# Retention rounds: GpSimd adds the absolute weights of two rounds, and TensorE sums the pair

## The edit

GpSimd gets a new task after each odd round: it adds the four heads' absolute values of the even round to those of the odd round, in place in the odd round's buffers (`add_pairs`), and counts them in a new semaphore, `paired`. TensorE's `norm` runs once per pair, at the end of the next even round, and reads the odd buffers alone. ScalarE's odd rounds wait for the sums of the pair before; its even rounds wait, head by head, for GpSimd's adds of the pair before. GpSimd's other tasks are the same, each now tied to a round. A semaphore, `w4_in`, is merged into `edges_in`, which also gets its count.

```diff
+            def add_pairs(b, r):
+                for j in range(PER_GROUP):
+                    pool.wait_ge(absolute, b * UNITS + r * PER_GROUP + (j + 1))
+                    pool.tensor_tensor(a_slots[1][:, j, :], a_slots[1][:, j, :], a_slots[0][:, j, :], ALU.add).then_inc(paired, 1)
+
+            def beside(b, r, attend, head, tail):
+                if r == 2 and tail:
                     divide(b - 1, 3)
                     scale_rows(b - 1, 2)
-                if head:
+                if r == 6 and head:
                     rotate_add(b + 1, 0, 0)
+                if r == 10:
+                    if head:
+                        rotate_add(b + 1, 0, 1)
+                    if attend:
+                        divide(b, 0)
+                    if tail:
+                        scale_rows(b - 1, 3)
+                    if head:
+                        part_rest(b + 1, 0, 0)
+                if r == 12 and head:
                     part_rest(b + 1, 0, 1)
...
+            def retention(b, attend, head, tail):
+                for r in range(ROUNDS):
+                    if attend and r % 2:
+                        add_pairs(b, r)
+                    beside(b, r, attend, head, tail)
...
             def norm(b, r):
                 ps, a = divmod(r, BLOCKS)
-                if a == 0:
+                if a == 1:
                     since(pe, sum_step, b * (4 * PASSES) + (4 * ps - 3))
-                pe.wait_ge(absolute, b * UNITS + (r + 1) * PER_GROUP)
+                pe.wait_ge(paired, b * (UNITS // 2) + (r // 2 + 1) * PER_GROUP)
                 for j in range(PER_GROUP):
                     last = pe.matmul(banks[ROWS * j:ROWS * (j + 1), 5, :], ones[:, 0:ROWS],
-                                     a_slots[r % 2][:, j, :], start=(a == 0), stop=(a == BLOCKS - 1))
+                                     a_slots[1][:, j, :], start=(a == 1), stop=(a == BLOCKS - 1))
                 last.then_inc(norms, 1)
...
-                    if attend and r:
+                    if attend and r and r % 2 == 0:
                         norm(b, r - 1)
...
                             act.wait_ge(masked, b * UNITS + (u + 1))
-                            since(act, norms, b * ROUNDS + (r - 1))
+                            if r % 2:
+                                since(act, norms, b * (ROUNDS // 2) + r // 2)
+                            else:
+                                since(act, paired, b * (UNITS // 2) + (r // 2 - 1) * PER_GROUP + j + 1)
                             act.activation(a_slots[r % 2][:, j, :], p_slots[r % 2][:, j, :], ACT.Abs).then_inc(absolute, 1)
...
             def take_sums(m, p):
                 g, qh = divmod(p, HALVES)
-                dve.wait_ge(norms, m * ROUNDS + (p + 1) * BLOCKS)
+                dve.wait_ge(norms, m * (ROUNDS // 2) + (p + 1) * (BLOCKS // 2))
```

More of the change, by code:

```diff
@@ L251, in build @@
         absolute = sem("absolute")
+        paired = sem("paired")
         norms = sem("norms")
@@ L382, in build @@
         vecB = sem("vecB")
-        w4_in = sem("w4_in")
         x3_in = [sem("x3_in_even"), sem("x3_in_odd")]
@@ L738, in _ @@
             sp.wait_ge(rec_out, 32 * IMAGES)
-            sp.dma_start(rlast, src_dram[LAST_SRC:LAST_SRC + 1, :].broadcast_to([P, VALS])).then_inc(w4_in, 16)
-            sp.dma_start(select_in, t_in["select12"]).then_inc(w4_in, 16)
+            sp.dma_start(rlast, src_dram[LAST_SRC:LAST_SRC + 1, :].broadcast_to([P, VALS])).then_inc(edges_in, 16)
+            sp.dma_start(select_in, t_in["select12"]).then_inc(edges_in, 16)
             def store_experts(b):
@@ L809, in scale_rows @@
                 pool.tensor_tensor(o_sb[:, p, :], o_sb[:, p, :], spread_sb[:, p % 2, :], ALU.mult).then_inc(hn_scaled, 1)
-            def retention(b, attend, head, tail):
-                if tail:
+            def add_pairs(b, r):
[4 more added lines that the diff above has]
+                if r == 2 and tail:
@@ L813, in retention @@
                     divide(b - 1, 3)
                     scale_rows(b - 1, 2)
-                if head:
+                if r == 6 and head:
                     rotate_add(b + 1, 0, 0)
[L817 to L824, removed]
-                    part_rest(b + 1, 0, 1)
@@ L832, in retention @@
+                if r == 12 and head:
+                    part_rest(b + 1, 0, 1)
+                if r == 18:
+                    if head:
+                        rotate_add(b + 1, 1, 0)
+                    if attend:
+                        divide(b, 1)
+                        scale_rows(b, 0)
+                if r == 22 and head:
                     rotate_add(b + 1, 1, 1)
                     part_rest(b + 1, 1, 0)
[L834 to L838, removed]
+                if r == 26:
+                    if head:
+                        part_rest(b + 1, 1, 1)
+                    if attend:
+                        divide(b, 2)
+                        scale_rows(b, 1)
@@ L2387, in _ @@
             dve.wait_ge(bound_step, 5)
-            dve.wait_ge(w4_in, 16 * 2)
+            dve.wait_ge(edges_in, 32 + 16 * 2)
             def leaky(out, z):
```

## What the kernel has to compute

```python
# per image, 8 heads, L = 1024 positions
qk = jnp.einsum('bhqd,bhkd->bhqk', qr, kr) * mask[None]
den = jnp.clip(jnp.abs(qk).sum(-1, keepdims=True), 1.0, 50000.0)
qk = qk / den
out = jnp.einsum('bhqk,bhkd->bhqd', qk, vr)
# then a norm of each head's rows, GELU, the product with Wo
```

## Baseline

| what | value |
|---|---|
| time, median of 3 runs | 4477.29 us (4473.71 to 4477.4) |
| profiled execution | 4476.03 us, span 4474.2 us |
| granted TensorE clock, mean | 0.81 of full speed |
| busy in the span | TensorE 3118.8 us, VectorE 2726.3, ScalarE 1704.8, GpSimd 1459.0 |
| mask products into the first spilled set (L1990) | first start 145.7 us, last start 1232.1 us |
| TensorE clock in 563 to 700 us | 0.94 of full speed |

### One profiled run, no edit

The page is one execution under the profiler, slowest core; times in us unless marked ns, Lnnn a source line. Parts: engine busy times, 40 slices in busy tenths (PEclk is TensorE's granted clock), DMA queues, the critical chain, the costliest instruction groups (busy, mean ns, idle before and its releaser), DMA issues.

```text
span 4474.2 us, 50142 instructions
## 1 busy us (share of the span) xinstructions
PE 3118.8 (70%) x13837; PEld 1493.0 (33%) x13839; DVE 2726.3 (61%) x3869; ACT 1704.8 (38%) x3327; POOL 1459.0 (33%) x1280
## 2 busy tenths in 40 slices
PE   1898898889856637660566677757877878766648
PEld 0222222222213226650344444413433334333322
DVE  2677787778737779999455555403443434544467
ACT  0587787778846525540333433321111111000000
POOL 0111121111003459990322111054435344455500
PEclk9999999999966669995666666678988889888778
DMA  6544324442211137670111001011101100000014
GB/s 209 137 128 119 82 79 118 132 118 51 77 58 64 68 106 230 205 215 15 33 33 31 24 24 34 26 38 23 24 21 22 26 17 17 12 3 4 4 47 178
DMA packets 247333, 319.22 MB, mean 71 GB/s; under 512 B 52300, under 2 KB 183436, under 8 KB 246680
## 3 DMA queue, kind: packets, MB, share of 16 engines
q1 hardware_dynamic: 217496, 296.77, 21.8%
q0 software_dynamic: 29696, 20.97, 2.8%
HBM read 170.95 MB, written 146.67 MB: 71 GB/s over the span
## 4 chain that ended last, share of the span: by engine, by line
PE 27%; another core or an unknown queue 16%; DVE 10%; issue 10%; POOL 5%; ACT 2%; DMA 1%; DVEq 0%; SPq 0%; POOLq 0%; ACTq 0%
PE banks L1388 10%; POOL arena L874 4%; PE banks L1266 3%; PE banks L1379 2%; PE banks L1328 2%; PE banks L1373 2%; PE banks L1279 1%; DVE arena L2054 1%; DVE arena L2331 1%; DVE mx L2333 1%; DVE arena L2340 1%; PE banks L1234 1%; PE banks L1313 1%; DVE arena L2283 1%
## 5 line engine op out<-in xcount | busy, mean ns | idle before, releaser
L1388 PE MATMUL banks<-arena 128*128 128x512 f32 (+1 forms) x1920 | 802.8, 567 | 197.7 <-DVE arena L2433 133.5
L2433 DVE TENSOR_TENSOR arena<-arena,banks 128x1280 f32<-128x1280 f32 x320 | 465.4, 1485 | 664.5 <-remote 459.6
L1388 PEld LDWEIGHTS banks<-arena 128*128 128x128 f32 x1920 | 393.1, 207 | 667.8 <-issue 508.3
L1990 DVE TENSOR_TENSOR keys<-banks,arena 128x512 f32<-128x512 f32 x512 | 317.8, 683 | 115.0 <-PE banks L959 75.1
L783 POOL TENSOR_TENSOR pool_spare<-pool_spare 128x1 f32<-128x1 f32 x54 | 14.8, 274 | 1099.6 <-DVE edges_now L2398 655.7
L1990 DVE TENSOR_TENSOR arena<-banks,arena 128x512 f32<-128x512 f32 x512 | 318.1, 682 | 89.8 <-PE banks L959 67.7
L906 POOL DMA_INDIRECT arena<-src_dram,edges_now x336 | 318.2, 947 | 105.8 <-issue 105.8
L906 POOL DMA_INDIRECT arena<-dst_dram,edges_now x336 | 317.8, 946 | 102.5 <-issue 102.5
L874 POOL TENSOR_TENSOR arena<-arena 128x256 f32<-128x256 f32 x144 | 338.2, 2382 | 20.9 <-ACT arena L1700 19.6
L1567 ACT ACTIVATE arena<-arena 128x512 f32<-128x512 f32 x512 | 285.7, 618 | 150.0 <-PE banks L982 79.6
L2235 DVE TENSOR_TENSOR keys<-keys 128x2048 f32<-128x2048 f32 x132 | 340.2, 2617 | 2.3
(11 more groups left out here) (391 smaller groups left out, 5768.4 us busy)
## 6 DMA issues: line engine op xcount, KB each, us to landing
sorted_dram<-zeros SPq DMA_DIRECT2D x8, 8192.0 KB, 27.2
arena<-in_w SPq DMA_DIRECT2D x150, 384.0 KB, 4.0
arena<-parts_dram SPq DMA_DIRECT2D x192, 128.0 KB, 4.8
experts_dram<-keys SPq DMA_DIRECT2D x64, 256.0 KB
keys<-experts_dram SPq DMA_DIRECT2D x8, 2048.0 KB, 8.4
parts_dram<-nodes SPq DMA_DIRECT2D x16, 768.0 KB, 3.3
slot_out_dram<-arena SPq DMA_DIRECT2D x40, 256.0 KB, 4.4
arena<-sorted_dram SPq DMA_DIRECT2D x150, 64.0 KB, 3.3
```

The lines of the kernel that those rows point to most:

```text
L1388: last = pe.matmul(banks[:, bank, 0:part.shape[1]], ohl[:, s, t, :], part, start=False, stop=False, skip_group_check=True)
L1990: dve.tensor_tensor(p_slots[r % 2][:, j, :], banks[:, j, :], table[:, PER_GROUP * g + j, at:at + HALF], ALU.mult).then_inc(masked, 1)
L2433: dve.tensor_tensor(rh[:, t % RH], oha[:, s, t:t + 1, :].broadcast_to([P, VALS, NB]), vals[:, t, :].unsqueeze(2).broadcast_to([P, VALS, NB ...
```

## Timing with the edit

The kernel now needs 3.4% more time.

The changed kernel takes 4627.15 us (median of 8 runs, 4618.9 to 4641.74) against 4477.35 us before: a ratio of 1.0338, with a 95% interval from 1.0322 to 1.0354. It is slower by 3.4%, about 150 us.

A forecast was written before the change was run, and what follows sets the result against it. The prediction took the ring of ScalarE, GpSimd and TensorE as the bound: 16 x 6.9 = 110, + 18 + 4 + 10 + 4 = 146 us per image against 136.6, eight times +9.5, so 4555 us, 8 in 10 between 4490 and 4640.

The forecast's parts named there:

- the sum: Retention stage, per image: 16 x 6.9 = 110, + 18 + 4 + 10 = 142, and 4: 146 us against 136.6.
- Halving the row sums saves at most 124 us: TensorE, retention stage: dropping every second group of row sums saves 15.5 us per image, 124 us over eight images.
- The ring takes 6.9 us per pair: ScalarE, GpSimd, TensorE: 0.55 absolute value + 5.1 adds + 0.97 row sums + some 0.3 signals, against 7.36 now.
- The inversions and GpSimd's own work lengthen the ring: After even rounds: ScalarE's four inversions add some 18 us per image, GpSimd's products and subtractions about 10.
- the 18: ScalarE: inversions of 4.9 us, four per image, cost some 18 us beyond the row sums' 0.97 that each hides.
- the 10 us for GpSimd's own work: GpSimd's products and subtractions, 1.28 us and more each, delay the adds behind inversions by about 10 us per image.
- Plain rounds still gain, and the other work in them costs little: Retention stage: plain rounds gain 0.45 us per pair, 7 us per image; other work costs 4 and 4 us.
- ScalarE's smaller work: ScalarE's work after even rounds other than the inversions, put at 4 us per image.
- VectorE's and TensorE's long rounds: Retention stage: long rounds of these two engines, put at 4 us per image.
- One image takes 136.6 us now: Retention stage before the change: the base of 136.6 us per image, from which the forecast loss of 9.5 was taken.
- The strongest way to the other side: ScalarE's and GpSimd's extra work overlaps the ring's waits; half of 124 us stays, 4415 us; faster by over 0.2%: 0.12.

## Looking back

### Why the prediction was right on the side and short on the size

The forecast was 4555 us, in a range from 4490 to 4640, and slower; 4627 us came, so the loss was about twice what the sum had.

The main cause of the loss is the ring that the change closes between three engines: ScalarE may write the odd rounds' buffers only when TensorE has summed the pair before, TensorE sums only when GpSimd has made four adds, and GpSimd adds only what ScalarE has written. With nine one-column adds in place of each full one, which keep the ring as long (5.16 us for four heads) and leave VectorE undisturbed, the kernel was still 3.07% slower than before, against 3.38% for the change itself. With the full adds made beside the sums, TensorE not waiting for them, the loss was gone (ratio 1.0008).

An image is 16 pairs of rounds. Four of them stand behind an inversion of the sums on ScalarE, twelve don't; the times below are averages over images 1 to 6.

- *Halving the row sums saves at most 124 us.* Right: with the even rounds alone summed and no adds, the kernel took 4358.84 us, 2.5% or some 113 us less than before.
- *The ring takes 6.9 us per pair.* Right for the shortest turns: where GpSimd had nothing else to do, sets of adds followed one another at 6.88 and 7.37 us. The second is no shorter than two plain rounds of the kernel before, which took 7.36.
- *The inversions and GpSimd's own work lengthen the ring.* Right in sum, and partly by luck. Four pairs behind inversions were forecast at 4 x 6.9 + 18 + 10 = 55.6 us per image; they took 54.1, against 37.8 before. At one of them TensorE waited 9.39 us for the adds where it had waited 2.70 us for ScalarE. But the 18 doesn't follow from its own figures: four inversions of 4.9 us, each less the 0.97 us of row sums that it hides, are 15.7. And of the 10 us for GpSimd's own work only 5.0 came back in these pairs when that work was put behind the adds. The four are not alike either: the one behind the last inversion grew by 0.5 us.
- *Plain rounds still gain, and the other work in them costs little: 4 us per image for ScalarE's smaller work and 4 for VectorE's and TensorE's long rounds.* This is the step that failed. Twelve pairs at 6.9 us and those 8 make 90.8 us; they took 105.5, more than the 103.1 of before. So 22.7 us came on top of the ring where the sum had 8. That was too little even for the kernel before, where the same pairs took 14.8 us more than 12 x 7.36. In eleven of them nearly all of the gain is gone: they took 90.5 us before, 79.9 without adds and 88.8 after. The ring alone eats most of it: with the nine one-column adds, which keep the ring's length and leave VectorE alone, they took 87.3. In the twelfth, in which VectorE rounds the image before for its convolution, the slowing of VectorE by the adds counts: 12.6 us before, 16.7 after, 11.5 with the one-column adds.
- *One image takes 136.6 us now.* This base was an average with the shorter first and last image in it. Images 1 to 6 took 140.9 us before and 159.6 after, 18.7 more, where the forecast had 9.5. The low base hid part of the miss: the sum's 146 us against 140.9 would have made eight times 5.1, a forecast of about 4518 us. That the time came inside the range owes something to this.
- *What the sum left out.* The adds slow VectorE. With full adds that TensorE didn't wait for, VectorE's busy time per image rose from 108.6 to 125.0 us, and the whole gain of the halved row sums, 2.5%, was gone. In the changed kernel TensorE waited for VectorE's mask products for 78.4 of 800 us, and for 31.7 with the one-column adds; but then it waited longer for GpSimd's adds, 116.5 us instead of 80.7, and only 0.3% was won. So this is not what makes the change slower, but it would have kept a version without the ring from being faster.
- *The strongest way to the other side, 4415 us because the ring doesn't limit,* needed short adds: with one-column adds and the same waits the kernel took 4407.31 us.

The share of TensorE's clock in the loss stays open. The granted clock was 0.87 after and 0.94 before in a stretch of about one image. An estimate from busy times between 300 and 1100 us: per image TensorE was busy for 603.64 / 800 x 159.6 = 120.4 us after, and for 707.74 / 800 x 126.7 = 112.1 us with the same number of row sums and no adds, at a clock of 0.95. How much of these 8 us lies in the ring no run shows. The clock alone doesn't make the loss: with the adds made beside the sums it was 0.89, as with the nine one-column adds, and the first of these kernels lost nothing.

### What to carry to other kernels

Work moved from the fullest engine to an idle one is paid for by where it lies: put into the only path that frees a single set of buffers, 5 us of adds per pair turned a saving of 2.5% into a loss of 3.4%. Before such a move, walk the ring of waits once around with its durations, and add what each engine in it does between its two steps, for much of that work no longer overlaps anything. Check the sum on the kernel as it is: here the terms for the extra work were too small for the kernel before already, 8 us where 14.8 were measured. Then ask whether the idle engine's work slows a neighbour: adds that TensorE didn't wait for were enough to cancel the gain.

### What the runs showed of the hardware

VectorE's operations with both operands in SBUF wait for GpSimd's adds, and for more than one of them. From the timeline of the kernel whose full adds TensorE doesn't wait for:

```profile
195.60 11.08 POOL L814 TENSOR_TENSOR keys<-keys,arena 128x512 f32<-128x512 f32 x9
...
198.89 0.68 DVE L1919 SCALAR_TENSOR_TENSOR keys<-arena,banks 128x512 f32<-128x512 f32 x1
199.60 8.85 DVE L1921 TENSOR_TENSOR keys<-keys,arena 128x512 f32<-128x512 f32 x1
...
206.64 1.26 POOL L795 TENSOR_TENSOR keys<-keys 128x512 f32<-128x512 f32 x1
```

GpSimd runs ten operations without a gap from 195.60 to 207.90 us. VectorE's operation with one operand in PSUM takes 0.68 us meanwhile; the next, with both in SBUF, starts at 199.60 and ends only at 208.45, when GpSimd's row is over. Even an operation on one column waits; in the changed kernel and in the one before (groups of VectorE, 294 to 1224 and 290 to 1110 us):

```profile
L1983 DVE TENSOR_TENSOR small<-small 128x1 f32<-128x1 f32 x6 | 6.2, 1038 | 0.2
```

```profile
L1965 DVE TENSOR_TENSOR small<-small 128x1 f32<-128x1 f32 x6 | 1.0, 160 | 0.2
```

Operations on a single tensor of 128x1024 in SBUF can be slowed too: one of VectorE's (L1968 before, L1986 after) took 0.69 us before, 1.63 after and 0.70 with the nine one-column adds. The mask products, with one operand in PSUM, kept their 0.68 us in every run. The Trainium skill, "SBUF — State Buffer", section "SBUF: two separate sides", says that VectorE and GpSimd share a pair of SBUF ports as an exclusive lock, which a VectorE operation with two SBUF inputs needs against a GpSimd operation that reads SBUF, and that the loser is fully blocked while the other holds it for its whole instruction. The trace agrees for the operations with two SBUF inputs (0.16 to 1.04 us, 0.69 to 1.80); the 8.85 us show a wait that outlasts several instructions of GpSimd's.

Nine adds of one column on GpSimd took as long as one of 512 columns (5.16 us for four heads, against 4.92 to 5.42) and left VectorE's operation with two operands in SBUF at 0.70 us.
